# Layer 0 of a four-layer kernel: x loaded through two queues, normalised group by group inside the base convolution, taps loaded early, last depthwise results stored unit by unit

## The edit

Tile 2 of x is cut in two column halves, its first 64 partitions loaded by SP, its other 64 by ACT's own queue. The group norm of layer 0 no longer applies the scale; base weights and taps are issued by SP within its block, after x, and POOL clears the buffers there. The normalising is done in the base convolution's block, by groups of 512 columns, three ahead of their use. The last batch of depthwise results is stored by 24 small transfers, six after each unit, instead of three at its end. The first pointwise block starts on 4 of its 14 row slices and waits for the others before the fifth. Some semaphores of layer 3 are now those of layer 0's stores, with their waits raised accordingly (left out below).

```diff
 # group_norm
             if x_dram is not None:
-                for t in range(NT):
-                    for p0, b, c0, n in pieces(t):
-                        sp.dma_start(xt[p0:p0 + n, t, :], x_dram[b, c0:c0 + n, :]).then_inc(loaded[t], 16)
+                for t in range(2):
+                    sp.dma_start(xt[:, t, :], x_dram[t, 0:128, :]).then_inc(loaded[t], 16)
+                for h in range(2):
+                    s = slice(HW // 2 * h, HW // 2 * (h + 1))
+                    sp.dma_start(xt[0:64, 2, s], x_dram[0, 128:192, s]).then_inc(rest_loaded[h], 16)
...
                 for k in range(8 if ready_stats is None else 0):
+                    if t == 2 and k % 4 == 0:
+                        dve.wait_ge(rest_loaded[k // 4], 32)
                     last = nc.vector.bn_stats(stats[:, t * 8 + k, :], xt[:, t, 512 * k:512 * k + 512])
...
-            if phased is not None:
-                for t in range(2):
-                    for r in range(4):
-                        o, x = by_phase(t, r)
-                        nc.vector.tensor_scalar(o, x, rs[:, t:t + 1], nb[:, t:t + 1], ALU.mult, ALU.add).then_inc(normed[t], 1)
...
         @block.scalar
         def _(act):
+            if x_dram is not None:
+                for h in range(2):
+                    s = slice(HW // 2 * h, HW // 2 * (h + 1))
+                    act.dma_start(xt[64:128, 2, s], x_dram[1, 128:192, s]).then_inc(rest_loaded[h], 16)
...
 # layer0_depthwise
+    def first_loads(sp):
+        sp.dma_start(w, inp["wbase"]).then_inc(base_loaded, 16)
+        sp.wait_ge(taps_cleared, NTB)
+        for n in range(NTB):
+            load_taps(sp, n)
+
+    def clear(pool):
+        for k in range(NTB):
+            nc.gpsimd.memset(w32[k][32:64], 0.0).then_inc(taps_cleared, 1)
+        pool.wait_ge(taps_cleared, NTB)
+        for k in range(2):
+            for a in range(2):
+                nc.gpsimd.memset(wh[k][:, a * WB:a * WB + WB + MD * a].bitcast(F32), 0.0).then_inc(taps_cleared, 1)
+        nc.gpsimd.memset(ext.rearrange("p s r n -> p (s r n)").bitcast(F32), 0.0).then_inc(ext_cleared, 1)
+
+    rs, nb = group_norm(nc, sem, norm_at, ps, inp, 0, ident, raw, x_dram=xin, apply=False, more_sp=first_loads, more_pool=clear)
+
+    def by_phase(t, g):
+        return (xn[:, t, 512 * g:512 * g + 512].rearrange("p (r y x) -> p r y x", r=4, y=16),
+                raw[:, t].rearrange("p (y r x f) -> p f r y x", y=16, r=4, x=8)[:, g])
...
-            store_out(NBATCH - 1)
+            n = NBATCH - 1
+            for k in range(UPB):
+                sp.wait_ge(dw_lo, UPB * n + k + 1)
+                for q in range(3):
+                    for t in range(2):
+                        c0 = 2 * BP * n + BP * t + 2 * k
+                        sp.dma_start(d_dram[:, QKV * q + c0:QKV * q + c0 + 2], stg[n % NSTG][PHASES * q:PHASES * (q + 1), BP * t + 2 * k:BP * t + 2 * k + 2]
+                                     ).then_inc(d_stored[n % NSTG], 16)
...
 # PE, base(m, g)
+                if m == 0:
+                    pe.wait_ge(x_vector, 2 * (g + 1))
+                    pe.wait_ge(x_scalar, g + 1)
...
 # ACT
+            def normalise(g):
+                o, x = by_phase(2, g)
+                nc.scalar.activation(o, x, ACT.Identity, bias=nb[:, 2:3], scale=rs[:, 2:3]).then_inc(x_scalar, 1)
+
+            for g in range(3):
+                normalise(g)
             taps(0)
             for g in range(8):
+                if g + 3 < 8:
+                    normalise(g + 3)
                 base(0, g)
...
 # DVE
-            for k in range(NTB):
-                nc.vector.memset(w32[k][32:64], 0.0).then_inc(taps_cleared, 1)
-            for k in range(2):
-                for a in range(2):
-                    nc.vector.memset(wh[k][:, a * WB:a * WB + WB + MD * a].bitcast(F32), 0.0).then_inc(taps_cleared, 1)
+            def normalise(g):
+                for t in range(2):
+                    o, x = by_phase(t, g)
+                    nc.vector.tensor_scalar(o, x, rs[:, t:t + 1], nb[:, t:t + 1], ALU.mult, ALU.add).then_inc(x_vector, 1)
+
+            for g in range(3):
+                normalise(g)
             for g in range(8):
+                if g + 3 < 8:
+                    normalise(g + 3)
                 base(0, g)
...
 # layer0_pointwise, FIRST = 4
-                    sp.dma_start(dst[:, 0:NK - 1], src[0:128 * (NK - 1)].rearrange("(k p) n -> p k n", p=128)).then_inc(d_loaded[j % NSLOT][f], 16)
+                    k0 = FIRST if j == 0 and f == 0 else 0
+                    if k0:
+                        sp.dma_start(dst[:, 0:k0], src[0:128 * k0].rearrange("(k p) n -> p k n", p=128)).then_inc(sem.first_rows, 16)
+                    sp.dma_start(dst[:, k0:NK - 1], src[128 * k0:128 * (NK - 1)].rearrange("(k p) n -> p k n", p=128)).then_inc(d_loaded[j % NSLOT][f], 16)
...
                 for k in range(NK):
+                    if i == 0 and k == FIRST:
+                        pe.wait_ge(d_loaded[0][0], 48)
...
-                    pe.wait_ge(d_loaded[j % NSLOT][i // 2 % 2], 48 * (j // NSLOT + 1))
+                    if i:
+                        pe.wait_ge(d_loaded[j % NSLOT][i // 2 % 2], 48 * (j // NSLOT + 1))
+                    else:
+                        pe.wait_ge(sem.first_rows, 16)
```

More of the change, by code:

```diff
@@ L176, in build, with group_norm @@
         layer3(nc, sem, fresh(), ps, inp, xt, xout, planes_d, conv_d, stats)
-def group_norm(nc, sem, ar, ps, inp, layer, ident, xt, x_dram=None, dst=None, phased=None, apply=True,
+def group_norm(nc, sem, ar, ps, inp, layer, ident, xt, x_dram=None, dst=None, apply=True,
                more_sp=None, more_pool=None, ready_stats=None):
@@ L201, in group_norm @@
     L = layer
-    def by_phase(t, r):
-        return (phased[:, t, :].rearrange("p (f r y x) -> p f r y x", f=8, r=4, y=16)[:, :, r],
-                xt[:, t, :].rearrange("p (y r x f) -> p f r y x", y=16, r=4, x=8)[:, :, r])
+    if x_dram is not None:
+        rest_loaded = [sem("norm_x_rest_loaded") for _ in range(2)]
     with nc.Block() as block:
@@ L236, in _ @@
             for t in range(NT):
-                if x_dram is not None:
-                    dve.wait_ge(loaded[t], 16 * len(pieces(t)))
+                if x_dram is not None and t < 2:
+                    dve.wait_ge(loaded[t], 16)
                 for k in range(8 if ready_stats is None else 0):
+                    if t == 2 and k % 4 == 0:
+                        dve.wait_ge(rest_loaded[k // 4], 32)
                     last = nc.vector.bn_stats(stats[:, t * 8 + k, :], xt[:, t, 512 * k:512 * k + 512])
@@ L267, in _ @@
             step(nc.vector.tensor_scalar(nb, nb, -1.0, None, ALU.mult))
-            if phased is not None:
-                for t in range(2):
-                    for r in range(4):
-                        o, x = by_phase(t, r)
-                        nc.vector.tensor_scalar(o, x, rs[:, t:t + 1], nb[:, t:t + 1], ALU.mult, ALU.add).then_inc(normed[t], 1)
-            elif apply:
+            if apply:
                 nc.vector.tensor_scalar(dst[:, 0], xt[:, 0], rs[:, 0:1], nb[:, 0:1], ALU.mult, ALU.add).then_inc(normed[0], 1)
@@ L303, in layer0_depthwise @@
     xn = ar.take(NT, HW)
[L304 to L307, removed]
+    norm_at = Arena(ar.mem, ar.at + 700)
+    norm_at.at = ar.at
+    ar.at += 700
     NM, NSTB, NWIN, NSTG, NTB = 5, 4, 3, 3, 3
@@ L315, in layer0_depthwise @@
     wh = [ar.take16(2 * WB + MD, dt=F16) for _ in range(2)]
+    raw = ar.mem[:, ar.at:ar.at + NT * HW].rearrange("p (t n) -> p t n", t=NT)
     stg = [ar.take16(2 * BP, 4 * BLOCKS, dt=F16) for _ in range(NSTG)]
@@ L322, in layer0_depthwise @@
     base_loaded = sem("l0_base_weights")
+    x_vector = sem("l0_x_normalised_by_vector")
+    x_scalar = sem("l0_x_normalised_by_scalar")
+    sem.first_rows = sem("l0_first_depthwise_rows_loaded")
     pw_in = sem("l0_pconv_weights_loaded")
@@ L329, in layer0_depthwise @@
     ext_stored = [sem("l0_shifted_stored") for _ in SHIFTED]
+    sem.shifted = (ext_stored, 16 * NM)
     base_sum = sem("l0_base_in_psum")
@@ L397, in dw_psum, with load_taps @@
         return ps[0:MD, dw_banks(u):dw_banks(u) + 2, :].rearrange("p t (q n) -> p t q n", q=2)
+    def load_taps(sp, n):
+        for t in range(2):
+            sp.dma_start(w32[n % NTB][64 * t:64 * t + TAPROWS], inp["wd"][TAPROWS * t:TAPROWS * (t + 1), n * BP * TAPS0:(n + 1) * BP * TAPS0]
+                         ).then_inc(w_loaded[n % NTB], 16)
+    def first_loads(sp):
[15 more added lines that the diff above has]
+                raw[:, t].rearrange("p (y r x f) -> p f r y x", y=16, r=4, x=8)[:, g])
     with nc.Block() as block:
@@ L401, in _ @@
         def _(sp):
[L402 to L405, removed]
             def store_base(m, g):
@@ L436, in store_out @@
                                  ).then_inc(d_stored[n % NSTG], 16)
[L438 to L441, removed]
             for g in range(8):
@@ L461, in _ @@
                     sp.wait_ge(w_hi, NTAP * (n + 1))
```

(24 more changed lines are left out.)

## The program it belongs to

```python
def _gn(v, G=32, eps=1e-05):
    g = v.reshape(B_, G, C_ // G, H_, W_)
    m = jnp.mean(g, axis=(2, 3, 4), keepdims=True)
    s = jnp.var(g, axis=(2, 3, 4), keepdims=True)
    return ((g - m) / jnp.sqrt(s + eps)).reshape(v.shape)

# _L0_conv_ref
base = _conv1x1(x, w_qkv)                                  # 192 -> 576 channels
qkv = concat([dwconv(base, w_dw3, 1), dwconv(base, w_dw5, 2), dwconv(base, w_dw7, 3)], axis=1)
qkv = _conv1x1(qkv, w_pconv)                               # 1728 -> 576 channels
...                                                        # attention over channels, then a 1x1 convolution

x = x + _L0_conv_ref(_gn(x), ...)
x = x + _L1_conv_ref(_gn(x), L1_conv_w_qkv)
x = x + _L2_conv_ref(_gn(x), ...)
x = x + _L3_conv_ref(_gn(x), ...)
```

## Where the time went without the edit

| what | us |
|---|---|
| time, median of three | 2541.14 |
| the profiled execution: its own time / its span | 2520.47 / 2518.7 |
| first statistics of x tile 0, 1, 2 begin | 8.44, 14.09, 24.02 |
| one column group of the base convolution on PE once under way (start to start) | 2.97 |
| last low half of the first eight groups done | 77.10 |
| window loads issued / first depthwise matmul | 84.43 / 91.22 |
| depthwise block from / pointwise block from | 45 / 568.6 |

### One profiled run, no edit

How to read it: one execution, slowest core, us unless ns; L and a number is a source line. 1 busy time by engine, 2 the same in 40 slices (tenths; PEclk the granted TensorE clock), 3 DMA queues, 4 the chain that set the end, 5 groups by cost and what they waited for, 6 DMA issues and landing times. The chain is left out here.

```text
span 2518.7 us, 36847 instructions
## 1 busy us (share of the span) xinstructions
PE 1939.4 (77%) x15660; PEld 1202.3 (48%) x15660; DVE 1286.7 (51%) x1312; ACT 803.1 (32%) x1265; POOL 865.8 (34%) x452
## 2 busy tenths in 40 slices
PE   2879789868999999999977768777677677774052
PEld 1467666756777777777734322222222222221031
DVE  6345444441111111111171165799999999978803
ACT  2446455540000000000132125633543533335410
POOL 1334333320000000000000040599899899983300
PEclk9899899888999999999988878889889989988555
DMA  5899999976232322221030041778688778863799
GB/s 160 251 325 321 323 298 313 312 230 215 86 93 84 91 86 90 87 88 31 5 97 11 0 138 22 161 196 217 172 212 217 205 178 214 218 175 89 224 216 292
DMA packets 194352, 424.50 MB, mean 169 GB/s; under 512 B 18348, under 2 KB 143276, under 8 KB 183564
## 3 DMA queue, kind: packets, MB, share of 16 engines
q1 hardware_dynamic: 181516, 415.85, 57.9%
q10 hardware_dynamic: 12672, 6.29, 0.9%
HBM read 299.33 MB, written 121.96 MB: 167 GB/s over the span
## 5 line engine op out<-in xcount | busy, mean ns | idle before, releaser
L698 PE MATMUL ps<-mem 128*128 128x288 f16 x5376 | 655.1, 287 | 19.3 <-DMA mem<-depthwise_out 19.3
L698 PEld LDWEIGHTS ps<-mem 128*128 128x128 f16 x5376 | 502.3, 98 | 158.1 <-DMA mem<-depthwise_out 19.6
L1669 POOL TENSOR_TENSOR mem<-mem 128x1024 f32<-128x1024 f32 x192 | 465.8, 2445 | 45.5 <-ACT mem L1603 43.1
L1578 PE MATMUL ps<-mem 128*128 128x512 f32 x768 | 419.7, 679 | 41.2 <-POOL mem L1669 37.5
L1064 POOL TENSOR_TENSOR mem<-mem 128x1536 f16<-128x1536 f32 x16 | 50.8, 3180 | 940.4 <-ACT mem L1042 940.4
L505 PE MATMUL ps<-mem 56*96 56x240 f16 (+1 forms) x5184 | 307.6, 280 | 81.0 <-DMA mem<-base_phases 45.4
L505 PEld LDWEIGHTS ps<-mem 56*96 56x96 f16 x5184 | 297.6, 128 | 105.7 <-DMA mem<-base_phases 50.7
L738 DVE TENSOR_TENSOR mem<-ps,mem 128x128 f16<-128x128 f32 x64 | 18.7, 292 | 591.3 <-ACT mem L759 591.3
L1698 DVE TENSOR_TENSOR_SCAN mem<-mem,ps 128x1024 f32<-128x1024 f32 x132 | 307.8, 2332 | 18.0 <-issue 10.3
L611 DVE TENSOR_TENSOR mem<-ps,mem 96x1024 f16<-96x1024 f32 x144 | 175.5, 1220 | 212.0 <-ACT mem L550 211.9
L1578 PEld LDWEIGHTS ps<-mem 128*128 128x128 f32 x768 | 154.8, 214 | 245.7 <-issue 136.8
(11 more groups left out here) (202 smaller groups left out, 1900.1 us busy)
## 6 DMA issues: line engine op xcount, KB each, us to landing
mem<-l_bc SPq DMA_DIRECT2D x504, 256.0 KB, 4.5
depthwise_out<-mem SPq DMA_DIRECT2D x108, 512.0 KB, 9.0
mem<-depthwise_out SPq DMA_DIRECT2D x32, 1664.0 KB, 10.7
mem<-base_phases SPq DMA_DIRECT2D x72, 448.0 KB
base_phases<-mem SPq DMA_DIRECT2D x56, 512.0 KB, 9.0
mem<-in_wd SPq DMA_DIRECT2D x72, 336.0 KB
mem<-l_planes SPq DMA_DIRECT2D x48, 252.0 KB
mem<-in_x SPq DMA_DIRECT2D x4, 2048.0 KB, 10.7
```

The costliest lines, as they stand in the source:

```text
L698: ins = nc.tensor.matmul(ps[:, 2 * (i % 2) + h, 0:HALF], d, pw[rows, wa, k, HALF * h:HALF * h + HALF], start=(k == 0 and n == 0), stop=(k ...
L1578: ins = nc.tensor.matmul(py[:, a, :], ident, hh[:, n % 4, 512 * a:512 * a + 512], start=(n % N == 0), stop=(n % N == N - 1))
L1669: nc.gpsimd.tensor_tensor(hh[:, n % 4, :], hh[:, n % 4, :], cs[:, n % 4, :], ALU.mult).then_inc(hc_pool, 1)
```

## Forecast, written ahead of the run

Where the change acts, PE was taken to idle while everything waits for one chain. Gains of 11.8 + 3 + 2.5 + 3.2 = 20.5 us gave 2520.5 us, 8 times in 10 between 2515 and 2527.

## On the chip

New time over old: 0.9968, so close to no change.

Timed together, twenty runs each, the kernel before takes 2530.32 us (median; 2522.89 to 2542.49) and the changed one 2522.4 us (2513.49 to 2532.54). The ratio is 0.9968, with a 95% interval of 0.9955 to 0.998: the change saves about 8.1 us, 5 to 11.4. The profiled execution of after took 2517.25 us, its span is 2515.5 us.

The account below looks back on a forecast made before the run.

Parts of the forecast that it names:

- Normalising: Start of layer 0, scale ready to first base matmul: 13.6 us shrinks, as PE needs one group only; 11.8 us off.
- x through two queues: Start, x load: third load overlaps the first two, but may delay them; 3 us of DVE's 5.1 us idle off.
- Stores unit by unit: End of depthwise block: last stores issued sooner, 24 issues of about 0.4 us keeping up with the units; 2.5 us off.
- my rival: Last stores: each of 24 takes 1.2 us to issue, landing 20 us later, x gain lost; 2546 us; slower, 0.02.
- First rows: Start of pointwise block: PE begins on 4 of 14 slices, works 3.4 us, then waits for the rest; 3.2 us off.
- What is taken off should stay off to the end: Whole kernel: what follows each chain waits for it, so the gains, 20.5 us in sum, reach the end.

## Looking back

### Why the prediction was right in its time and too large in its gain

I forecast 2520.5 us (2515 to 2527; the sum itself gives 2520.6), and the kernel takes 2522.4 us. But I had taken off 20.5 us from 2541.14, the median of three runs at the upper end of what the kernel before does; beside twenty runs of it (2530.32) the gain is 8.1 us (5 to 11.4). The starting point was 10.8 us too high and the gain 12.4 us too large, so the time was hit by luck.

The main cause of the measured outcome is the normalising moved under the base convolution, with its weights already loaded: from the scale's being ready to the first base matmul 13.6 us shrank to 2.0. With this start alone (x on one queue) the kernel took 10.1 us less than before, ratio 0.996 (0.9939 to 0.998). Of the 13.6 us, 9.0 were DVE's normalising and the rest the border of the blocks and the load of the weights; the two were not timed apart. The second queue for x gives part of it back.

**Normalising, forecast -11.8 us: right in size.** 13.6 to 2.0 us is -11.6. But I had written that DVE's share of a group (1.2 us of normalising, 1.3 us of low halves) fits under PE's 2.97 us, and where GpSimd copied beside it, it did not. Timeline of the changed kernel:

```profile
52.12 1.98 PE L514 MATMUL ps<-mem 128*128 128x512 f32 x4
...
52.47 2.76 DVE L651 TENSOR_SCALAR mem<-mem 128x512 f32<-128x512 f32 x2
52.62 2.15 POOL L615 COPY mem<-mem 128x1792 f16<-128x1792 f16 x1 [1.74 <-DVE mem L640]
...
55.10 1.98 PE L514 MATMUL ps<-mem 128*128 128x512 f32 x4
```

The two normalising operations of a group took 2.76 us instead of 1.34 (two eighths of 5.35, while GpSimd was idle). With 1.28 us of low halves that is 4.0 us a group for three groups in a row, over the 2.98 us at which PE's groups start; PE keeps its pace all the same, as the three groups normalised ahead absorb it.

**x through two queues, forecast -3 us: wrong, +3.7 us.** This is the step that failed most: "The third load now overlaps the first two" (the third tile of x, two transfers of 64 partitions each) took idle DMA engines for granted; that it may delay them I had written too, but priced at nothing beyond 2 us of the 5. Rows of the stretches 8 to 12 and 16 to 20 us (us, busy time of each engine, granted clock, DMA share, GB/s), of the kernel before:

```profile
8.00:12.00 4.00, 0.00 (x0) 0.00 (x0) 3.56 (x6) 0.00 (x0) 0.00 (x0) 1.00 1.01 434
16.00:20.00 4.00, 0.00 (x0) 0.00 (x0) 2.93 (x5) 0.00 (x0) 0.00 (x0) 1.00 1.01 217
```

and of the changed kernel:

```profile
8.00:12.00 4.00, 0.00 (x0) 0.00 (x0) 0.00 (x0) 0.00 (x0) 4.00 (x2) 1.00 0.97 236
```

The DMA queues from 8 to 12 us (packets, MB, time as a share of 16 engines; q1 is taken for SP's queue, q10 for ACT's), of the kernel before and then of the changed one:

```profile
q1 hardware_dynamic: 109, 1.74, 101.2%
```

```profile
q1 hardware_dynamic: 50, 0.61, 61.9%
q10 hardware_dynamic: 54, 0.34, 35.0%
```

In the kernel before the DMA engines were full while x came in. Loading a tile of 128 partitions they moved 434 GB/s, loading tile 2, 64 partitions at a time, 217 GB/s, at the same share of 1.01. So tile 2 is dear in engine time, and there was no gap to fill. Starting half of it beside tile 0 slowed tile 0 down too, and not only by the engines' time that it took: SP's queue had 61.9% of that time but moved 0.61 MB instead of 1.74, so its packets took 1.7 times as long for a byte as alone. The two queues together moved 236 GB/s, and DVE's first statistics began at 13.53 instead of 8.44 us. The whole of x also lands later, at 28.3 us (last issue at 2.3, 26.0 to landing) instead of 24.0. DVE's end is set by tile 1, which came at 22.96 instead of 14.09 us: from there it had no further wait. In the kernel before with this load alone, with no clearing on GpSimd beside it, tile 0 came at 14.71 us and the time rose by 2.8 us, ratio 1.0011 (1.0 to 1.0022). The changed kernel with x on one queue started its base convolution 2.6 us sooner and came to 0.9949 instead of 0.9968, though these two intervals overlap. So the late statistics are shown in each trace, but what they cost in time is not well known: the changed kernel with ACT's transfers held back until tile 1 had landed started its base convolution 1.1 us later still, and measured 0.9947 (0.9931 to 0.9963).

The Trainium skill bears on this in two places. The Trainium skill, SBUF — State Buffer, "Door 1: The DMA port swizzle", says that partitions 0 to 63 reach only 8 of the 16 ports on the DMA side, with some 218 GB/s as the limit against 436 for all 128; the 217 and 434 GB/s above agree. The same page of the Trainium skill, "Can I just issue two DMAs to hit both halves?", answers no: a transfer at partition 0 and one at partition 64 together were measured 6% faster than one, as all run on the same 16 engines. No run here shows it, as the two halves of tile 2 were hardly in flight together in any of them.

**Stores unit by unit, forecast -2.5 us: mis-sized, -1.0 us.** I took 0.4 us for an issue; 24 took 13.00 us, 0.54 each (not the 1.2 us of my rival, by which the kernel would have become slower). The last three units end 1.9 us apart, but the six issues that each gives to SP take 3.3 us, so SP falls behind, and ends 6.2 us after the last unit, 1.8 us before the next block's loads; the three large ones were issued 2.7 us after it, and the loads followed 6.3 us later. The landing was saved and nearly spent on issuing. Even the 1.0 us is not safe: in the traces of the eight kernels timed (before, changed and six variants) the time from the last unit to these loads is 9.0 us in all three with large stores, and 8.0, 9.1, 9.6, 9.0 and 6.6 us in the five with small ones.

**First rows, forecast -3.2 us: mis-sized, -4.4 us.** I expected PE to wait again before the fifth slice. The merged row of PE's first 168 matmuls lasts 22.70 us, and in it PE shows no further wait for a transfer; before it lasts 23.21. From the first load to the first gram product, the matmul that follows the second pointwise block, it is 26.8 us instead of 31.2. Timeline, before and then after:

```profile
599.82 0.58 PE L708 MATMUL ps<-mem 128*96 128x96 f32 x4
```

```profile
592.06 0.58 PE L753 MATMUL ps<-mem 128*96 128x96 f32 x4
```

Of this 3.9 us lie ahead of the first pointwise matmul (4.1 us after the loads instead of 8.1). The new end of the block alone, small stores and first rows, measured 0.9986 (0.9966 to 1.0006), which is not clear of the scatter.

**"What is taken off should stay off to the end": right within what could be measured, with 1.3 us off in these two traces for a reason I had left out.** Timeline of the first two depthwise units on PE (36 matmuls each), kernel before and then changed kernel:

```profile
91.22 5.54 PE L505 MATMUL ps<-mem 56*96 56x256 f16 x72 [9.38 <-DMA mem<-base_phases]
```

```profile
83.69 6.83 PE L533 MATMUL ps<-mem 56*96 56x256 f16 x72 [9.90 <-DMA mem<-base_phases]
```

Before, the 72 matmuls took 5.54 us and followed 9.4 us without work; now they take 6.83 us and follow 9.9. In the stretches that hold them, 83 to 91 us after and 91 to 97 us before, the mean granted clock is 0.59 and 0.71: after the change most of the two units ran at the lower of the two levels, 1.2 GHz. In the four other kernels with the new start (the normalising within the base convolution) they took 5.59, 6.17, 6.92 and 7.08 us, in the two others with the old start 5.70 and 5.79 us, so the loss is not the same in each execution.

At the first unit's low half the two traces differ by 7.3 us, at the last unit's end by only 2.35 us. I can't put that on the change: in three traces of kernels with the old start, with the same code for the block up to its last unit, it lasted 463.7 to 480.1 us from the first unit to the last, and the trace of before was the shortest of all eight. A start made 13.0 us later by extra passes of statistics cost 11.1 us in the end, with some 6 us to either side. The same scatter stands in the layers behind, where nothing was changed: from the first gram product to the end three of the eight traces have 1918.9, 1919.2 and 1919.8 us, the other five 1922.5 to 1923.7 us, and kernels with the old and the new start are in both sets.

The terms as the two traces show them, -11.6 + 3.7 - 1.0 - 4.4 and 1.3 for the clock, give -12.0 us. Measured are -8.1 us (5 to 11.4 less). About half a microsecond lies outside the interval, and the depthwise block's longer mean with the new start (476.8 against 472.3 us, five traces and three) would fit that it takes back a little of an early start. With a spread of 16 us among equals that is not shown; it stays open.

### What to carry to other kernels

Before a transfer is moved to a second queue, look at the DMA share of the stretch: a share of 1.0 at half the rate is a full engine, not a free one, and what is started beside the first tile delays the first tile. Work that only feeds an elementwise step ahead of a long loop belongs into that loop, a few groups ahead of its use; and a term of a few microseconds needs more than one trace of a kernel whose executions scatter by 20 us.

### What the runs showed that I had not expected

- Splitting x over two queues delayed not only tile 0 (13.5 and 14.7 us against 8.4 and 9.1) but all of x: landed at 28.3 us against 24.0 us, for the same bytes. Where ACT's transfers were held back until tile 1 had landed and issued from 15.43 us, they moved nothing before 20 us.
- In three kernels with the old start the depthwise block, its code unchanged up to the last unit, took 463.7, 473.1 and 480.1 us. The mean granted clock from 95 to 560 us was 0.92 in the shortest and 0.89 in the longest of the eight, and the rate of the DMA engines 300 and 292 GB/s. Kernel before, then the one with the new start alone:

```profile
95.00:560.00 465.00, 390.74 (x5394) 321.70 (x5390) 223.78 (x208) 240.89 (x348) 166.83 (x164) 0.92 0.94 300
```

```profile
95.00:560.00 465.00, 386.05 (x5148) 318.90 (x5144) 214.54 (x200) 231.05 (x335) 163.97 (x160) 0.89 0.95 292
```

- Two normalising operations of 128 x 512 on DVE take 0.73 us each when GpSimd is idle, but beside a copy on GpSimd the second takes 2.12 us. Rows of the two operations at 52.5 us, of the copy beside them, and of two operations at 60.2 us with no copy (min/median/max ns, first and last start), changed kernel:

```profile
L651 DVE TENSOR_SCALAR mem<-mem x2: 737/1427/2117, 52.5 to 53.1; 128x512 f32<-128x512 f32 x2
L615 POOL COPY mem<-mem x1: 2147/2147/2147, 52.6 to 52.6; 128x1792 f16<-128x1792 f16 x1
L651 DVE TENSOR_SCALAR mem<-mem x2: 732/732/733, 60.2 to 60.9; 128x512 f32<-128x512 f32 x2
```

The first operation has its normal length. The copy, begun 0.15 us behind it, takes 0.46 us more than its 1.69 us elsewhere, about as long as that operation still ran; the second operation ends 0.5 us after the copy. The Trainium skill, SBUF — State Buffer, "Who interferes with whom", says that such scaling operations on DVE, in its faster modes, take a port pair that GpSimd needs too, and that the one that comes second waits for the whole of the other; these durations agree, each engine in its turn waiting for the other.
